# Reordering two attention halves: a PSUM bank for each head set, and value products at another place

**Trace summary.** The page is one execution under the profiler, slowest core; times in us unless marked ns, Lnnn a source line. Parts: engine busy times, 40 slices in busy tenths (PEclk is TensorE's granted clock), DMA queues, the critical chain, the costliest instruction groups (busy, mean ns, idle before and its releaser), DMA issues.

```text
span 137.1 us, 3534 instructions
## 1 busy us (share of the span) xinstructions
PE 120.4 (88%) x1428; PEld 100.0 (73%) x1428; DVE 75.2 (55%) x297; ACT 61.4 (45%) x108; POOL 35.7 (26%) x38
## 2 busy tenths in 40 slices
PE   5899999999859889599999998799669999999940
PEld 4588789875547679288697887588559897999930
DVE  3449489785736637747173785530854708333450
ACT  0763432676713632546843471953160633333300
POOL 6700000011309950309909400000030590000000
PEclk9999999999999999999999999999986999999997
DMA  3959850000000000000000000000000030000002
GB/s 100 224 146 255 262 167 7 0 0 2 0 5 5 5 5 0 0 0 2 0 5 5 0 5 0 0 5 0 0 5 0 0 77 2 5 0 0 0 18 59
DMA packets 7677, 4.69 MB, mean 34 GB/s; under 512 B 2519, under 2 KB 7150, under 8 KB 7662
## 3 DMA queue, kind: packets, MB, share of 16 engines
q1 hardware_dynamic: 7030, 4.20, 11.4%
q10 hardware_dynamic: 632, 0.28, 0.7%
HBM read 3.95 MB, written 0.52 MB: 33 GB/s over the span
## 4 chain that ended last, share of the span: by engine, by line
PE 61%; DVE 14%; issue 10%; ACT 6%; POOLq 4%; POOL 1%; DVEq 0%; ACTq 0%
PE b_o L1125 7%; PE b_t L1125 5%; POOLq L68 4%; PE b_y L951 4%; PE b_s L873 3%; PE b_s L877 3%; PE b_s L874 3%; PE b_h L873 3%; PE b_h L874 3%; PE b_h L877 3%; DVE x_tok L759 2%; PE b_h L1029 2%; PE b_y L1145 2%; PE b_h L1048 1%; PE b_s L890 1%
## 5 line engine op out<-in xcount | busy, mean ns | idle before, releaser
L463 ACT ACTIVATE p<-b_s 128x512 f32<-128x512 f32 x22 | 13.0, 600 | 14.3 <-PE b_s L877 11.9
L1125 PEld LDWEIGHTS b_o<-w_s,p 128*128 128x128 f32 x128 | 15.3, 192 | 2.2 <-DVE x_tok L759 1.6
L1125 PE MATMUL b_o<-w_s,p 128*128 128x128 f32 x128 | 15.9, 277 | 0.7 <-DVE x_tok L759 0.7
L1125 PEld LDWEIGHTS b_t<-w_s,p 128*128 128x128 f32 x116 | 15.4, 208 | 1.2 <-issue 0.7
L1125 PE MATMUL b_t<-w_s,p 128*128 128x128 f32 x116 | 16.0, 295 | 0.0
L298 POOL TENSOR_TENSOR expo<-euler,rt 128x32 f32<-128x32 f32 x2 | 10.9, 5449 | 9.7 <-DVE rt L601 9.7
L328 POOL TENSOR_TENSOR w_l<-w_s,w_h 128x512 fp32r<-128x512 f32 x4 | 5.1, 1294 | 28.2 <-DVE hn L693 23.7
L315 POOL TENSOR_TENSOR vx<-vc,vmask 128x512 f32<-128x512 f32 x8 | 9.9, 1278 | 7.5 <-ACT vc L438 7.5
L759 DVE SCALAR_TENSOR_TENSOR x_tok<-b_o,gates,x_tok 128x128 f32<-128x128 f32 x32 | 9.0, 344 | 5.2 <-PE b_o L1125 5.0
L463 ACT ACTIVATE p<-b_h 128x512 f32<-128x512 f32 x10 | 5.9, 598 | 10.7 <-PE b_h L877 6.1
L323 POOL TENSOR_TENSOR x_tok<-x_tok 128x512 f32<-128x512 f32 x2 | 2.5, 1273 | 30.4 <-DVE hn L693 30.4
(11 more groups left out here) (265 smaller groups left out, 259.3 us busy)
## 6 DMA issues: line engine op xcount, KB each, us to landing
w_s<-in_L_ffn_w SPq DMA_DIRECT2D x1, 1024.0 KB, 7.1
x_tok<-in_x SPq DMA_DIRECT2D x6, 64.0 KB, 2.9
out<-x_tok SPq DMA_DIRECT2D x6, 64.0 KB
wgate<-in_L_cond_w_gate SPq DMA_DIRECT2D x1, 256.0 KB, 3.4
wup<-in_L_cond_w_up SPq DMA_DIRECT2D x1, 256.0 KB, 4.0
wdown<-in_L_cond_w_down SPq DMA_DIRECT2D x1, 256.0 KB, 3.9
proj<-in_L_ffn_in_proj_w SPq DMA_DIRECT2D x1, 192.0 KB, 2.3
x_tok<-in_x ACTq DMA_DIRECT2D x2, 64.0 KB, 2.3
```

Of the source, the lines that this page charges most:

```text
L463: nc.scalar.activation(p[:, k % RING], b_h[c][i][:], ACT.Gelu).then_inc(act_gel, 1)
L1125: return pe.matmul(dst, p[:, (FB * c + i) % RING, g * P:(g + 1) * P], w2_s[:, i], start=first, stop=(u == 1), skip_group_check=True)
```

**Old kernel.**

| what | before |
|---|---|
| time, median of 3 runs | 139.48 us (139.04 to 141.49) |
| the profiled execution's own time | 139.12 us |
| its span in the trace | 137.1 us |
| mean granted TensorE clock | 0.982 |
| PE busy | 120.4 us (88%) |
| VectorE busy | 75.2 us (55%) |
| ScalarE busy | 61.4 us (45%) |
| GpSimd busy | 35.7 us (26%) |

**Reference program.**

```python
y  = cond_moe(x)                                   # 8 routed experts + a shared one
qkv = layernorm(y, ln1) @ in_proj_w.T + in_proj_b
s  = einsum("sbnd,tbnd->bnst", q, k) / sqrt(8)     # 16 heads, causal mask
a  = einsum("bnst,tbnd->sbnd", softmax(where(causal, s, -inf)), v)
x1 = y + a @ out_proj_w.T + out_proj_b
h  = layernorm(x1, ln2)
gates = top2(softmax(h @ router_w.T))
out = x + x1 + sum_e gates[e] * (gelu(h @ w1[e]) @ w2[e])
```

**Patch.** Both halves of the second half's bank table are merged: each head set has a bank of its own for scores, transposes and value products. The two score pairs of the second half then follow each other, and `values_up(1)` goes right behind `query(1)`. The transposes, value products, `att_T(1)` and `project(1)` come earlier among the first half's experts on TensorE, and ScalarE's and VectorE's lists follow. In the first half `values_up(0)` goes right behind `query(0)`, `block_up(1, 4)` ahead of `key(0)`, a shift by the row maxima between the mask and the products of the second score pair, and `mids(1, 3)` ahead of the transposes.

```diff
-        b_sc = [[b_s0, b_s1, b_h0, b_h1], [b_h0, b_h1, b_h0, b_h1]]
-        b_pv = [[b_s0, b_s1, b_h0, b_h1], [b_y, b_y, b_w, b_w]]
+        b_sc = [[b_s0, b_s1, b_h0, b_h1], [b_h0, b_h1, b_w, b_y]]
...
             gelu(0, 4)
-            gelu(0, 5)
             k_copy(1)
             q_copy(1)
             k_spread(1)
             v_copy(1)
-            for i in range(6, 10):
-                gelu(0, i)
+            gelu(0, 5)
             for r in range(RT):
                 soft_exp(1, r)
             prob_T(1, 0)
             prob_T(1, 1)
-            gelu(0, 10)
-            gelu(0, 11)
+            gelu(0, 6)
+            gelu(0, 7)
             prob_T(1, 2)
             prob_T(1, 3)
-            gelu(0, 12)
-            gelu(0, 13)
+            for i in range(8, 12):
+                gelu(0, i)
             att_T(1)
-            gelu(0, 14)
-            gelu(0, 15)
+            for i in range(12, FB):
+                gelu(0, i)
...
-                at = 0 if c == 0 else (r % 2) * GROUPS * VW
-                dve.wait_ge(pe_pv, RT * c + (r + 1 if c == 0 else r // 2 * 2 + 2))
+                dve.wait_ge(pe_pv, RT * c + r + 1)
...
             mids(1, 2)
+            mids(1, 3)
             row_max(2)
             row_max(3)
             prob_T(0)
             prob_T(1)
-            attend(0, 0)
-            attend(0, 1)
-            mids(1, 3)
-            attend(0, 2)
-            attend(0, 3)
+            for r in range(RT):
+                attend(0, r)
...
-            soft_max(1, 0)
-            soft_max(1, 1)
+            for r in range(RT):
+                soft_max(1, r)
             accumulate(0, 1)
-            soft_max(1, 2)
-            soft_max(1, 3)
             accumulate(0, 2)
-            accumulate(0, 3)
             attend(1, 0)
             attend(1, 1)
-            accumulate(0, 4)
+            accumulate(0, 3)
             attend(1, 2)
             attend(1, 3)
+            accumulate(0, 4)
...
-            def scores(c, pair):
+            def scores(c, pair, shifted=()):
...
                 elif c:
-                    pe.wait_ge(dve_dif, 2)
+                    pe.wait_ge(act_v, HALVES)
...
+                for r in shifted:
+                    shift(r)
...
             def prob_T(c, r):
                 pe.wait_ge(act_exp, RT * c + r + 1)
-                if c:
-                    pe.wait_ge(*((dve_dif, 3 + r) if r < 2 else (act_pT, r + 1)))
...
             block_gate(1, 4)
+            block_up(1, 4)
             key(0)
             query(0)
-            block_up(1, 4)
+            values_up(0)
             weights_up(1, 1)
             scores(0, 0)
-            values_up(0)
             weights_up(1, 2)
-            shift(0)
+            weights_up(1, 3)
+            scores(0, 1, shifted=(0,))
             shift(1)
-            scores(0, 1)
-            weights_up(1, 3)
             prob_T(0, 0)
+            shift(2)
             prob_T(0, 1)
-            shift(2)
             shift(3)
+            values(0, 0)
             prob_T(0, 2)
-            values(0, 0)
+            values(0, 1)
             prob_T(0, 3)
-            values(0, 1)
             values(0, 2)
             values(0, 3)
...
             ffn_up(0, 4)
-            ffn_up(0, 5)
             key(1)
             query(1)
+            values_up(1)
+            ffn_up(0, 5)
+            scores(1, 0)
+            scores(1, 1)
             ffn_down(0, 1)
-            values_up(1)
             ffn_up(0, 6)
             ffn_up(0, 7)
-            scores(1, 0)
             ffn_down(0, 2)
+            prob_T(1, 0)
+            prob_T(1, 1)
+            values(1, 0)
+            prob_T(1, 2)
+            values(1, 1)
+            prob_T(1, 3)
             ffn_up(0, 8)
             ffn_up(0, 9)
-            scores(1, 1)
             ffn_down(0, 3)
+            values(1, 2)
+            values(1, 3)
             ffn_up(0, 10)
             ffn_up(0, 11)
             ffn_down(0, 4)
-            prob_T(1, 0)
-            prob_T(1, 1)
-            values(1, 0)
-            values(1, 1)
-            prob_T(1, 2)
-            prob_T(1, 3)
+            att_T(1)
             ffn_up(0, 12)
-            values(1, 2)
-            values(1, 3)
+            project(1)
             ffn_up(0, 13)
             ffn_down(0, 5)
-            att_T(1)
             ffn_up(0, 14)
-            project(1)
             ffn_up(0, 15)
             ffn_down(0, 6)
             norm_T(3)
```

More of the change, by code:

```diff
@@ L729, in attend @@
             def attend(c, r):
-                at = 0 if c == 0 else (r % 2) * GROUPS * VW
-                dve.wait_ge(pe_pv, RT * c + (r + 1 if c == 0 else r // 2 * 2 + 2))
+                dve.wait_ge(pe_pv, RT * c + r + 1)
                 if c:
                     dve.wait_ge(pe_aT, c)
-                o = b_pv[c][r][:, at:at + GROUPS * VW].rearrange("p (g v) -> p g v", v=VW)
+                o = b_sc[c][r][:, 0:GROUPS * VW].rearrange("p (g v) -> p g v", v=VW)
                 link(dve.reciprocal(rsum[:, r], o[:, :, HG * HD:VW]))
@@ L1058, in values @@
                         q = g * GB + b
-                        ins = pe.matmul(b_pv[c][r][b * SEQ:(b + 1) * SEQ, at + g * VW:at + (g + 1) * VW],
+                        ins = pe.matmul(b_sc[c][r][b * SEQ:(b + 1) * SEQ, g * VW:(g + 1) * VW],
                                         probT[:, r, q * SEQ:(q + 1) * SEQ], vx[:, q, r], start=True, stop=True)
```

**Outcome.** The kernel now needs 4.7% less time.

The changed kernel took 134.13 us as the median of four runs (131.88 to 137.71), beside 139.26 us before. The ratio is 0.953, with a 95% interval of 0.939 to 0.968: about 6.5 us less. The profiled execution took 132.83 us with a span of 130.8 us, against 139.12 and 137.1 us before.

What follows compares the result with a forecast made beforehand. TensorE was taken as the bound through both attention stages and in the tail. Terms: 2.5 us of wait, 1.6 of lost clock and 1.5 in the first half, sum 5.6 us, so 133.9 us, range 131.6 to 136.8.

Steps and rivals of the forecast that it cites:

- 2.5 us of wait go: Second half, before norm_T(3): more expert products behind project(1) cover the layer norm, removing TensorE's 2.52 us wait.
- its 5.7 us: Second half: expert products between project(1) and norm_T(3) after the change, instead of 2.5 us; two blocks more follow project(1).
- TensorE's pauses between head sets may shrink: TensorE's own pauses between head sets, about 1 us in all, may shrink a little; not in the sum.
- 1.6 us of lost clock go: Behind the norm_T(3) wait: an expert's down part no longer takes 3.59 us against 1.95; about 1.6 us less.
- 1.5 us in the first half, by earlier values and earlier spreading: First half: values start about 3 us earlier, so GpSimd's spreading and the chain to norm_T(1) come earlier; 1.5 us, estimated.
- may return: First half: TensorE's 1.71 us pause at the value products may return, since as many small products stand in a row.
- The way to the other side: Small products pause TensorE 1.7 us in each half; bunched ScalarE exponentials and GELUs delay experts 3 us: about 140 us.

**Why the prediction was right, and where its way was not.**

The forecast was 133.9 us, 5.6 us less; 134.13 was measured, and about 6.5 us less by the ratio. In the two traces the spans differ by 6.3 us.

**Main cause.** The second half's projection of the attention output moved ahead of two more up parts and one more down part of the experts, about 3.0 us of work. Before, TensorE ran out of work 2.52 us before the second layer norm was through; after, it works without a pause until 0.22 us behind the norm's end. With the projection alone put back the wait was there again at 2.51 us and the kernel took 135.5 us (ratio to the kernel before 0.976, against 0.953); with nothing but the projection and the transposes ahead of it moved forward on the old banks the ratio was 0.979. With the second half's part of the change alone the time from that half's first norm to the end fell by 4.1 us of the 6.3 in the trace.

**"2.5 us of wait go", because more expert work follows the projection: right.** (In its words the prediction counted one up block and one down block that go behind the projection, which gives 5.0 us of work behind it; they are two and one, and its 5.7 us fits the 5.73 us of the trace.) The stretch between the second half's first norm and its second fell from 36.27 to 33.80 us, by 2.47. Nothing else in it got shorter: 36.27 less the wait of 2.52 is 33.75. The remark that TensorE's pauses between head sets may shrink did not come true. With the projection put back the same stretch was 36.94 us, so the separate banks and the new order of the heads did not by themselves make TensorE's list run better; they let the heads end early enough for the projection to move. Without them the move went only part of the way and left 0.73 us of wait.

**"1.6 us of lost clock go": right in the two traces compared, but not a sum that each execution pays.** Behind the wait the trace fell by 1.92 us, from 36.46 to 34.54. With the wait filled by products that nobody reads, and nothing else changed, the profiled execution gained 1.64 us there, and its clock stayed full. But an execution with the first half's part alone, and one of the changed kernel with the projection put back, had the same wait (2.53 and 2.51 us) and full clock behind it, 2.05 us for the part that took 3.59. Over ten runs the filled wait gained only 0.4% (0.996, 0.990 to 1.002). The prediction took one trace's clock for a fixed price; what the clock costs on average stays open. The other 0.3 us of the 1.92 was not explained.

**"1.5 us in the first half, by earlier values and earlier spreading": the size was near (1.94 us measured), but the way to it was wrong, so the near size is luck.** The prediction put the gain on GpSimd's spreading and the chain behind it. Spreading did begin 3.4 us earlier (37.80 instead of 41.21), but the first half's second norm came only 1.9 us earlier, with TensorE's wait for it unchanged at 1.62 us, and in no trace is a wait of TensorE put down to the spread values. What paid is that the value products now stand where TensorE had waited for the spread keys. With them alone put back behind the scores of the changed kernel, that wait was 1.25 us, TensorE's unexplained pause 1.63 instead of 1.08 us, and the way from the first half's first norm to the second half's first 1.65 us longer. The wait for the keys stood in the trace of the kernel before, 0.56 us ahead of the mask products, and was not counted; in the changed kernel it is gone:

```profile
35.55 0.71 PE L1020 MATMUL b_s<-causal_r,ident_r 128*128 128x512 f32 x2 [0.56 <-ACT kx L432]
```

```profile
35.85 0.69 PE L1012 MATMUL b_s<-causal_r,ident_r 128*128 128x512 f32 x2
```

**TensorE's pause of 1.71 us for no visible reason "may return": right.** It came back at 1.08 us in the first half, and a second one of 0.37 us came in the second half, where there had been none.

**The way to the other side**, about 140 us, needed 1.7 us of pause in each half, and the experts held up by 3 us by ScalarE's bunched exponentials and GELUs; the pauses were 1.08 and 0.37 us, and TensorE reached the second norm with no wait at all.

**What to carry to other kernels.**

When the fullest engine idles for a result that another engine makes from its own output, count the work that is on its list from that output on: the wait is the latency of the round trip (here 6.2 us from project(1)'s start to the norm) less the work from that start on (3.6 us), and moving the producing call forward by a few blocks removes it. Extra buffers are worth what they let one move, and a cheap reorder on the old buffers shows first how much that is. A product that depends on nothing recent belongs where the engine waits, not behind the wait.

**What the runs showed that was not expected.**

TensorE's pause "issue", in which it waits for nothing that the profile shows, seems to follow the instruction stream. It stood at the same place of TensorE's list in both orders, with 195 matmuls between norm_T(0) and it: 13 larger ones, and then 64 for the scores and 118 for the values before, 128 for the values and 54 for the scores after, so that ten products of the group were left each time. In both traces a packet of the instruction queue had begun shortly before. The DMA view of the kernel before from 37.0 to 38.4 us, in 40 slices, and of the changed kernel from 36.0 to 36.9:

```profile
DMA  0000000000000000000000900000000000000000
...
q8 instruction: 1, 0.02, 3.9%
```

```profile
DMA  0000000000009000000000000000000000000000
...
q8 instruction: 1, 0.02, 6.1%
```

The packet begins at 37.77 us (slice 23 of 40) and at 36.27 (slice 13); TensorE goes on at 40.20 and 38.63, that is 2.43 and 2.36 us later. The second half's pause of 0.37 us ends at 69.71, with a packet beginning in the 13th of 40 slices from 67 to 68 us, 2.4 us earlier. In the other six traces TensorE goes on 2.4 to 2.9 us after such a packet began in the first half. How long the pause is would then depend on how much TensorE still has to do when the packet begins: 0.72 us before (37.77 to 38.49), 1.28 us after (36.27 to 37.55). This is read from the traces, and no run was made for it, so the cause is not shown. The Trainium skill, "Runtime: NRT & Kernel Launch", section Instruction fetch mechanics, says that the sequencer fetches the next block of instructions while it runs the current one and that the cost is mostly hidden; here 1.71 us before and 1.08 us after were not, if the pause is that fetch.
